# Key products moved ahead of the state products in the delta rule, keys scaled by the decay on their copy, inverse read from turned copies, and the projection's squares on ScalarE

**Profiler page.** One profiled execution on the slowest core, in us unless ns is written; L12 is line 12 of the kernel. 1 busy time (PEld: TensorE's weight loads), 2 busy tenths in 40 slices (PEclk: granted clock), 3 DMA queues, 4 the chain that ended last, 5 costly groups with the idle time before them and its releaser, 6 DMA issues. The chain is left out here.

```text
span 7919.1 us, 109602 instructions
## 1 busy us (share of the span) xinstructions
PE 6293.9 (79%) x35306; PEld 3908.5 (49%) x35306; DVE 4116.9 (52%) x7330; ACT 3144.3 (40%) x6113; POOL 1022.8 (13%) x935
## 2 busy tenths in 40 slices
PE   7777389999978886888888867777747888888876
PEld 4444233333344454445444433333326888888865
DVE  3333576666711111222222268787867777777731
ACT  2222057777732221111111144444435566665631
POOL 0000000000024333000000022222210111111110
PEclk8888689999989998999899988888867888888888
DMA  2122122222223333000100022222233333333334
GB/s 80 68 73 69 40 62 59 59 59 57 48 62 71 63 69 78 32 32 32 47 32 32 24 94 85 89 86 89 85 82 111 115 119 109 115 119 119 109 116 138
DMA packets 683865, 599.76 MB, mean 76 GB/s; under 512 B 264400, under 2 KB 564048, under 8 KB 674656
## 3 DMA queue, kind: packets, MB, share of 16 engines
q1 hardware_dynamic: 644448, 509.31, 21.0%
q0 software_dynamic: 38400, 83.91, 4.5%
q10 hardware_dynamic: 512, 0.53, 0.0%
HBM read 362.79 MB, written 230.82 MB: 75 GB/s over the span
## 5 line engine op out<-in xcount | busy, mean ns | idle before, releaser
L708 DVE TENSOR_REDUCE c_mx<-c_p 128x1 f32<-128x512 f32 (+3 forms) x1216 | 757.3, 659 | 342.1 <-PE c_p L576 177.0
L1407 DVE SCALAR_TENSOR_TENSOR g_y<-g_raw,g_taps,g_y 128x512 f32<-128x512 f32 x960 | 828.5, 929 | 15.7 <-DVEq L1406 7.0
L682 ACT ACTIVATE c_pr<-c_p 128x512 f32<-128x512 f32 (+1 forms) x1216 | 662.9, 577 | 323.6 <-PE c_p L590 201.3
L1308 PE MATMUL g_pP<-g_xT,g_wp 128*128 128x512 f32 x1280 | 638.9, 647 | 20.8 <-DMA g_norm_w<-norm_w 19.0
L574 PE MATMUL c_p<-c_ks,c_qs 96*128 96x512 bf16 (+3 forms) x1536 | 491.7, 342 | 102.1 <-DMA c_ks<-queries_keys 48.2
L590 PE MATMUL c_p<-c_qs,c_ks 120*128 120x512 bf16 (+3 forms) x1536 | 472.2, 331 | 45.1 <-ACT c_pr L682 43.0
L1308 PEld LDWEIGHTS g_pP<-g_xT,g_wp 128*128 128x128 f32 x1280 | 258.3, 208 | 373.0 <-issue 309.4
L1268 POOL TENSOR_TENSOR g_sq<-g_z 128x512 f32<-128x512 f32 x256 | 314.7, 1229 | 944.0 <-ACT g_z L1341 943.7
L574 PEld LDWEIGHTS c_p<-c_ks,c_qs 96*128 96x128 bf16 x1536 | 149.9, 98 | 466.7 <-DVE c_mx L708 290.1
L1760 PE MATMUL j_pS<-j_S,j_kq 128*128 128x64 f32 x1024 | 194.4, 369 | 228.6 <-DVE j_S L2047 227.8
L886 DVE TENSOR_TENSOR e_hid<-e_pU,e_gel 128x512 f32<-128x512 f32 x128 | 88.5, 692 | 528.7 <-PE e_pU L848 396.2
(11 more groups left out here) (312 smaller groups left out, 12776.9 us busy)
## 6 DMA issues: line engine op xcount, KB each, us to landing
delta_keys_queries<-g_z SPq DMA_DIRECT2D x256, 256.0 KB, 2.3
j_kq<-delta_keys_queries SPq DMA_DIRECT2D x64, 1024.0 KB
j_kf<-delta_keys_queries SPq DMA_DIRECT2D x66, 512.0 KB, 4.5
j_al<-alpha SPq DMA_DIRECT2D x66, 512.0 KB, 4.7
queries_keys<-a_parts SPq DMA_DIRECT2D x64, 384.0 KB, 2.4
delta_values<-g_vn SPq DMA_DIRECT2D x16, 1024.0 KB, 4.3
silu_gate<-g_gate_w SPq DMA_DIRECT2D x16, 1024.0 KB, 6.3
j_v<-delta_values SPq DMA_DIRECT2D x64, 256.0 KB
```

What stands on the lines that cost most here:

```text
L682: act.activation(pr[:, u % RING, 0:nh * width], p2[:, u % 3, 0:nh * width], AF.Exp).then_inc(exp_done, 1)
L708: dve.tensor_reduce(mx[:, h:h + nh, q, c // W], p1[:, turns1[u] % 2, 0:nh * width].rearrange("p (j n) -> p j n", j=nh), AX.X, ALU.max).the ...
L1308: mm = pe.matmul(pP[:, m % 2], wp[:, k, m, :], xT[:, s, k, :], start=k == 0, stop=k == K2 - 1)
L1407: dve.scalar_tensor_tensor(y[:, m % 4], raw[:, m % 4, tap:C + tap], taps[:, m, tap:tap + 1], y[:, m % 4], ALU.mult, ALU.add).then_inc(tile ...
```

**Old kernel.**

| what | value |
| --- | --- |
| time, median of three | 7920.14 us |
| profiled execution: time, span | 7920.61 us, 7919.1 us |
| mean granted clock of TensorE | 0.864 |
| busy over the span: PE, DVE, ACT, POOL | 79%, 52%, 40%, 13% |
| L1407 taps on DVE, 128x512 | x960, 929 ns each |
| L1268 squares on POOL, 128x512 | x256, 1229 ns each |
| L1341 silu on ACT, 128x512 | x320, 628 ns each |
| L1876 decay-scaled `ud` on ACT, 128x64 (5950 to 7500 us) | x456, 339 ns each; eight of one turn 1.75 us |
| PE at L1760 waiting for `S` (5950 to 7500 us, 57 turns) | 218.9 us |

**Computes.**

```python
q = _causal_dw_conv_silu(x @ Wq, conv_q).reshape(bsz, seq_len, H, KD)   # H 8, KD 128
k = _causal_dw_conv_silu(x @ Wk, conv_k).reshape(bsz, seq_len, H, KD)
v = _causal_dw_conv_silu(x @ Wv, conv_v).reshape(bsz, seq_len, H, VD)   # VD 64
q = _l2norm(q)     # needs the sums of squares over KD
k = _l2norm(k)
def step(state, inp):
    q_t, k_t, v_t, a_t, b_t = inp
    retained = jnp.einsum('bhvk,bhk->bhv', state, k_t)
    a4 = a_t[..., None, None]
    b4 = b_t[..., None, None]
    rk = retained[..., None] * k_t[:, :, None, :]
    vk = v_t[..., None] * k_t[:, :, None, :]
    state = a4 * (state - b4 * rk) + b4 * vk
    o_t = jnp.einsum('bhvk,bhk->bhv', state, q_t)
    return (state, o_t)
```

**Modification.** In the projection the squares leave GpSimd for ScalarE, one block behind the silu, and TensorE's sums follow one block later. In the delta rule TensorE makes the key products of `front` before it waits for the state, and their transposes before the solve's products; the state update follows the output products directly. The decay to the chunk's end is multiplied into the keys as they are copied from PSUM, and the copy `ud` disappears. ScalarE copies the next turn's inverse blocks before the blocks of `c4`. On VectorE the decay scan moves from the end of the turn before to the head of a turn, and the products with `dT` and the sum over `oo` move earlier. The inverse reads a transposed `nt` and a transposed copy of a part of `inv` so that its innermost steps are contiguous.

```diff
--- before.py
+++ after.py
@@ -1256,16 +1256,11 @@
...
         def _(pool):
-            pool.sem_inc(squared, MQK)
             with pool.Fori(0, B) as b:
...
                     pool.dma_start(xT[:, s], xt[b, s]).then_inc(x_in[s], 16)
-                    for m in range(MQK):
-                        pool.wait_ge(z_ready, this(n, M, m + 1))
-                        pool.wait_ge(summed, this(n, MQK, (m - 8) // 4 * 4 + 4))
-                        pool.tensor_tensor(sq[:, m % 8], z[:, m % 4], z[:, m % 4], ALU.mult).then_inc(squared, 1)
@@ -1307,8 +1302,8 @@
                         mm.then_inc(p_made, 1)
-                        if m >= 7 and m % 4 == 3:
-                            sums(pe, n, m - 7)
+                        if m >= 8 and m % 4 == 0:
+                            sums(pe, n, m - 8)
                         if m == 2:
@@ -1321,13 +1316,14 @@
                             mm.then_inc(g_made, 1)
+                    sums(pe, n, MQK - 4)
                     for v in range(MV):
...
         def _(act):
-            for q, per in ((p_copied, M), (z_ready, M), (v_copied, MV), (g_silu, T), (ab_ready, 1), (nsq_ready, 1), (sums_copied, 1)):
+            for q, per in ((p_copied, M), (z_ready, M), (v_copied, MV), (g_silu, T), (ab_ready, 1), (nsq_ready, 1), (sums_copied, 1), (squared, MQK)):
                 act.sem_inc(q, per)
@@ -1340,6 +1336,12 @@
+            def square(act, n, m):
+                act.wait_ge(z_ready, this(n, M, m + 1))
+                act.wait_ge(summed, this(n, MQK, (m - 8) // 4 * 4 + 4))
+                act.activation(sq[:, m % 8], z[:, m % 4], AF.Square).then_inc(squared, 1)
             def copy_v(act, n, v):
@@ -1360,6 +1362,8 @@
                             silu(act, n, m - 3)
+                        if 4 <= m < MQK + 4:
+                            square(act, n, m - 4)
                         if m == 5:
@@ -1753,6 +1757,14 @@
                 s, t, f, fs = b % 2, (b + 1) % 2, (b + 1) % B, b % 2
+                if front:
+                    pe.wait_ge(f_in[fs], fills(c, b, 8, 48))
+                    pe.wait_ge(na_ready, this(n + 7, 1))
+                    for h in range(H):
+                        mm = pe.matmul(pA[:, h // HG, (h % HG) * P:(h % HG + 1) * P], kf[:, fs, h, :], kf[:, fs, h, :], start=True, stop=True)
+                        if h % HG == HG - 1:
+                            mm.then_inc(kk_made, 1)
                 if body:
@@ -1764,14 +1776,6 @@
-                if front:
-                    pe.wait_ge(f_in[fs], fills(c, b, 8, 48))
-                    pe.wait_ge(na_ready, this(n + 7, 1))
-                    for h in range(H):
-                        mm = pe.matmul(pA[:, h // HG, (h % HG) * P:(h % HG + 1) * P], kf[:, fs, h, :], kf[:, fs, h, :], start=True, stop=True)
-                        if h % HG == HG - 1:
-                            mm.then_inc(kk_made, 1)
                 if next1:
@@ -1791,6 +1795,13 @@
+                if front:
+                    for g in range(2):
+                        pe.wait_ge(at_ready, this(n + 8, 2, g + 1))
+                        for h in range(HG):
+                            mm = pe.transpose(pA[:, g, h * P:(h + 1) * P], at[:, g * HG + h, :], ident[:])
+                        mm.then_inc(at_turned, 1)
                 if body:
@@ -1807,13 +1818,6 @@
-                if front:
-                    for g in range(2):
-                        pe.wait_ge(at_ready, this(n + 8, 2, g + 1))
-                        for h in range(HG):
-                            mm = pe.transpose(pA[:, g, h * P:(h + 1) * P], at[:, g * HG + h, :], ident[:])
-                        mm.then_inc(at_turned, 1)
                 if next1:
@@ -1827,6 +1831,10 @@
                     mm.then_inc(o_made, 1)
+                    pe.wait_ge(kn_ready, this(n, 1))
+                    for h in range(H):
+                        mm = pe.matmul(pS[:, 0, h * V:(h + 1) * V], kn[:, s, h, :], u[:, h, :], start=True, stop=True)
+                    mm.then_inc(s_made, 1)
@@ -1835,13 +1843,6 @@
-                if body:
-                    pe.wait_ge(ud_ready, this(n, 1))
-                    pe.wait_ge(kn_ready, this(n, 1))
-                    for h in range(H):
-                        mm = pe.matmul(pS[:, 0, h * V:(h + 1) * V], kn[:, s, h, :], ud[:, h, :], start=True, stop=True)
-                    mm.then_inc(s_made, 1)
                 if next1:
@@ -1869,12 +1870,8 @@
                     act.wait_ge(o_made, last(n, 1))
+                    act.wait_ge(s_made, last(n, 1))
                     act.copy(flat(u[:]), pS[:, 0]).then_inc(u_ready, 1)
-                    act.wait_ge(pt_ready, this(n, 1))
-                    act.wait_ge(s_made, last(n, 1))
-                    for h in range(H):
-                        cp = act.activation(ud[:, h], pS[:, 0, h * V:(h + 1) * V], AF.Copy, scale=dend[:, s, h:h + 1])
-                    cp.then_inc(ud_ready, 1)
@@ -1893,21 +1890,14 @@
                     act.copy(flat(q64[0:64]), pX[0:64]).then_inc(q64_ready, 1)
+                    act.wait_ge(pt_ready, this(n + 1, 1))
                     for g in range(2):
                         act.wait_ge(kn_turned, this(n + 1, 2, g + 1))
-                        cp = act.copy(flat(kn[:, t, g * HG:(g + 1) * HG]), pB[:, g])
+                        for h in range(g * HG, g * HG + HG):
+                            cp = act.activation(kn[:, t, h], pB[:, g, (h % HG) * P:(h % HG + 1) * P], AF.Copy, scale=dend[:, t, h:h + 1])
                     cp.then_inc(kn_ready, 1)
...
                     act.copy(X[0:64, t, :, 64:128], pQ[0:64].rearrange("p (h n) -> p h n", h=H)).then_inc(x64_ready, 1)
-                if front:
-                    act.wait_ge(na_ready, this(n + 8, 1))
-                    if b % 4 == 0:
-                        act.wait_ge(inv_taken, this(c * 2 + b // 4 + 1, 1))
-                    for r in range(4):
-                        rows = slice(r * Q, r * Q + Q)
-                        cp = act.copy(c4[rows, :, b % 4, :].rearrange("p j h -> p h j"), na[rows, b, :, rows])
-                    cp.then_inc(c4_ready, 1)
@@ -1919,6 +1909,15 @@
                     cp.then_inc(blocks_ready, 1)
+                if front:
+                    act.wait_ge(na_ready, this(n + 8, 1))
+                    if b % 4 == 0:
+                        act.wait_ge(inv_taken, this(c * 2 + b // 4 + 1, 1))
+                    for r in range(4):
+                        rows = slice(r * Q, r * Q + Q)
+                        cp = act.copy(c4[rows, :, b % 4, :].rearrange("p j h -> p h j"), na[rows, b, :, rows])
+                    cp.then_inc(c4_ready, 1)
@@ -1955,32 +1954,36 @@
             def inverse_8(c, b):
                 dve.wait_ge(c4_ready, this(c * B + (b // 4) * 4 + 7, 1))
-                dve.transpose(flat(nt[:]), c4[:].rearrange("p j t h -> p (j t h)")).then_inc(inv_taken, 1)
+                dve.transpose(nt[:].rearrange("p i j -> p j i"), c4[:].rearrange("p j t h -> p j (t h)")).then_inc(inv_taken, 1)
                 dve.wait_ge(inv_taken, this(c * 2 + b // 4 + 1, 1))
                 for i in range(1, 8):
-                    mult_sum(strided(inv, i, [[8 * Q + 8, 4], [Q, i]]), strided(nt, i, [[8 * Q + 8, 4], [0, i], [Q, i]]),
+                    mult_sum(strided(inv, i, [[8 * Q + 8, 4], [Q, i]]), strided(nt, i * Q, [[8 * Q + 8, 4], [0, i], [1, i]]),
                              strided(inv, 0, [[8 * Q + 8, 4], [Q, i], [1, i]]), [4, i, i])
-                for a in (0, 16):
-                    mult_sum(strided(half, 0, [[1, 8], [8, 8]]), strided(nt, a * Q + a + 8, [[1, 8], [0, 8], [Q, 8]]),
+                dve.tensor_copy(turned_inv[:, :, 0:8].rearrange("p (a i) m -> p a i m", a=2), strided(inv, 8 * Q + 8, [[16 * Q + 16, 2], [1, 8], [Q, 8]]))
+                for k, a in enumerate((0, 16)):
+                    mult_sum(strided(half, 0, [[1, 8], [8, 8]]), strided(nt, (a + 8) * Q + a, [[Q, 8], [0, 8], [1, 8]]),
                              strided(inv, a * Q + a, [[0, 8], [Q, 8], [1, 8]]), [8, 8, 8])
-                    mult_sum(strided(inv, a * Q + a + 8, [[1, 8], [Q, 8]]), strided(inv, (a + 8) * Q + a + 8, [[1, 8], [0, 8], [Q, 8]]),
+                    mult_sum(strided(inv, a * Q + a + 8, [[1, 8], [Q, 8]]), strided(turned_inv, k * 128, [[16, 8], [0, 8], [1, 8]]),
                              strided(half, 0, [[0, 8], [8, 8], [1, 8]]), [8, 8, 8])
...
-                mult_sum(strided(half, 0, [[1, 16], [16, 8]]), strided(nt, 16, [[1, 16], [0, 8], [Q, 16]]),
+                dve.tensor_copy(turned_inv[:], strided(inv, 16 * Q + 16, [[1, 16], [Q, 16]]))
+                mult_sum(strided(half, 0, [[1, 16], [16, 8]]), strided(nt, 16 * Q, [[Q, 16], [0, 8], [1, 16]]),
                          strided(inv, 0, [[0, 16], [Q, 8], [1, 16]]), [16, 8, 16])
-                mult_sum(strided(half, 8 * 16, [[1, 16], [16, 8]]), strided(nt, 8 * Q + 16, [[1, 16], [0, 8], [Q, 8]]),
```

(38 more changed lines are left out.)

**After the run.** Change in run time: -2.9%.

The kernel after takes 7697.15 us (median of four, 7679.33 to 7702.2) beside 7920.25 us for the kernel before on the same chip: a ratio of 0.9712, 95% interval 0.9695 to 0.9729, or 223 us less. The profiled execution took 7694.16 us with a span of 7692.6 us.

A forecast was written before the change was run, and what follows sets the result against it. The delta rule was taken as bound alternately by VectorE and by serial products with waits, the projection by VectorE slowed by GpSimd. Delta rule 240 us and projection 160 us off 7920 gave 7520 us, range 7370 to 7680.

The forecast's parts named there:

- Delta rule, 15 us in each four turns: Delta rule: four turns fall from 109 us to about 94, 15 us x 16 = 240 us.
- The base of that sum, 27.2 us for a turn: Delta rule before the change: a turn takes about 27.2 us, from 1550 us for 57 turns.
- My 94 us for four turns: Delta rule after the change: four turns take about 94 us instead of 109.
- Key products in the gap ahead of the state: Delta rule, TensorE: 3.28 us of key products move into its 5.2 us of standing before the state is added.
- The state add 3 to 4 us sooner in a turn without inverse work: Delta rule: in a turn without inverse work the state add should come 3 to 4 us sooner.
- `ud` off the path from solve to state: Delta rule: the change takes 1.75 us of `ud` copies out of the path from solve to state.
- Contiguous inverse: Delta rule, VectorE: contiguous reads save perhaps 2 us in four turns.
- Projection: Projection: up to 220 us of VectorE time comes back; 10 us for each of 16 tiles, 160 us, gained.
- below the others: Projection, ScalarE: 256 squares add 160 us to 596 busy of 1240, so it stays below the other engines.
- The strongest way to the other side, two function tables: Projection, ScalarE: different tables for silu and square cost some 500 us, ending near 8000 us; slower overall given 0.04.

**Why the prediction was right in direction and too large.**

The kernel gained 223 us, from 7920 to 7697 us; I forecast 7520 us, with 7680 as the upper bound. The largest part, 128 us, came from the projection, where GpSimd no longer runs beside VectorE. The delta rule gave about 99 us: the new order and the contiguous inverse filled idle time of TensorE, and the same products ran 22 us longer. One part of the change, the state's products moved ahead of the 64-wide join, cost 45 to 50 us of the gain. The single parts don't add up, since each was measured with the others in place.

- **Delta rule, 15 us in each four turns: wrong, and the largest error (240 us forecast, 99 measured).** The sum took a gain from the turns and let no turn pay for it. Measured from one state add (the addition on VectorE that completes a turn's state) to the next, four turns fell from 102.6 to 95.0 us. Three kinds of turn gave nearly 13 us together, and the turn with the small inverses took 5.2 back.

- **The base of that sum, 27.2 us for a turn: wrong.** I divided a stretch of 1550 us by 57 turns. That stretch began with turns that have no state work, so its first 75 us or so hold no full turn; measured, a turn took 25.6 us. My 94 us for four turns after the change is near the measured 95.0 us by luck: a base too high by 6 us and a gain too high by 7 us cancel.

- **Key products in the gap ahead of the state: right.** With the key products, their transposes and VectorE's order put back together, the kernel took 7838.9 us instead of 7697.2, so this order is worth 142 us beside the rest. TensorE's idle time in the stage fell from 302 to 181 us.

- **The state add 3 to 4 us sooner in a turn without inverse work: that turn gained more, and the next one paid.** It fell from 23.2 to 17.8 us, and the next one grew from 26.4 to 31.6 us. In the order before, TensorE made the state's products while ScalarE copied the 64-wide join. With the state's products ahead of the join it stands 0.76 us in each turn. Moving those products back behind the join, and nothing else, gave 20.9 and 27.5 us for the two turns and brought the kernel from 7697.2 to 7652.2 us.

- **What those products cost: the clock, which the sum left out.** With the products back behind the join TensorE stood longer in the stage (210 against 181 us) but was busy for 1355 us instead of 1434 us with the same products, at a granted clock of 0.85 instead of 0.81. So the 49 us of the stage come from products that ran at the upper level. In the turn with the small inverses, in groups of the slow kind, the level fell to 1.2 GHz at the start. Sixteen key products then took 3.78 us (2.05 at 2.4 GHz), sixteen state products 3.52 (1.97) and the query products 3.62 us, all in a row. That turn took 32.8 us at a mean granted clock of 0.74 there, and 30.0 us at 0.88 in the quick groups. In the latter it is still longer than the 27.5 us with the products moved back, so the clock isn't all of it. The same 0.76 us stood elsewhere without a fall of the clock, so the gap alone doesn't decide. That the place of the products does is shown; by what exactly the clock falls stays open. From 6646 to 6654 us TensorE was busy for all 8.00 us at a granted clock of 0.50, and from 6656 us on it had 1.00. The Trainium skill (TensorE: Matmul & The Clock Gate, "What's actually happening") says that "activity releases the throttle". The trace agrees only in part: the level did rise under work, but full occupation by these products didn't bring it back at once, and the measurement decides.

- **`ud` off the path from solve to state: no gain.** I counted its 1.75 us. With the decay put back on the solve's result and the products behind the join the kernel took 7658.8 us, against 7652.2 us with the decay on the keys' copy and the same place: 7 us, within the spread. A likely reason, not tested apart, is that TensorE had the joins and transposes to do meanwhile. The keys' copy also grew, from two of 580 ns to eight of 363 ns issued in 2.13 us.

- **Contiguous inverse: right, too small.** I gave it 2 us in four turns. With the inverse alone put back the kernel took 7775.9 us, 79 us more, or about 5 us in four turns. A product over 2048 elements took 3718 ns with an innermost step of 32 elements on one input and 2280 ns with a step of one. The Trainium skill (SBUF — State Buffer, "Door 1: The DMA port swizzle (why `[64,N]` ≈ `[32,N]`)") says that accesses which leave a 16-byte line each time lose bandwidth, four fp32 elements fitting in one; the trace agrees in direction.

- **Projection: right in mechanism, 160 us predicted, 119 us in the trace and 128 us with this part alone.** The taps (VectorE's convolution steps) gave back 178 us of VectorE's busy time (828.5 to 650.3 us). With GpSimd squaring a tile that nobody reads, the taps went from 746 back to 954 ns on average and the kernel from 7793.3 to 8005.7 us: contention is shown, and worth 212 us. The Trainium skill (SBUF — State Buffer, "SBUF: two separate sides") says that VectorE, when it reads two SBUF inputs, and a GpSimd instruction that reads SBUF lock one shared port pair for a whole instruction; the trace agrees, since a tap and the spare squares read SBUF, no instruction waits for the squares, and single taps took 1549 ns while the median stayed at 746. The mis-sized term is ScalarE. I had it "below the others" by its busy share, but its queue is in order: a square stands ahead of the next block's copies, and VectorE's idle time ahead of a block rose from 182 to 288 us. With GpSimd loaded in both cases the kernel with the squares on ScalarE took 84 us more, of which an estimated 23 us are slower taps.

- **The strongest way to the other side, two function tables: didn't happen.** A square took 627 ns beside silus of 631 ns, and no idle time and no table load stands before it.

**What to carry to other kernels.**

When an operation moves to an engine that has idle time, look at what waits behind it in that engine's queue; a busy share of 50% says nothing about the 60 to 84 us that the move cost here. When a turn gets shorter, measure the whole period: moving the state's products ahead of a short hand-over to ScalarE made one turn 3.1 us shorter and the next 4.1 us longer. Set TensorE's busy time for the same products beside its idle time: here the better kernel stood idle for longer, and won by the clock. Take the base of a per-turn sum from one event to the same event a period later, not from a stretch divided by a count.

**What was not expected of the hardware.**

- GpSimd's elementwise work with results that nobody reads made the whole kernel 212 us slower: VectorE's two-input operations took 954 ns on average instead of 746.
- TensorE ran at 1.2 GHz through nearly back-to-back work: from 6638 to 6655 us it was busy 16.14 of 17 us with a granted clock of 0.52.
- Two turns with the same work, both with TensorE busy nearly throughout, took 20.4 us at a granted clock of 0.70 and 15.1 us at 0.99.

```profile
6645.00:6660.00 15.00, 15.00 (x158) 14.63 (x158) 9.03 (x13) 7.09 (x14) 2.31 (x4) 0.65 0.57 191
6664.00:6680.00 16.00, 15.24 (x92) 15.02 (x91) 9.15 (x12) 10.43 (x22) 2.31 (x4) 0.57 0.45 131
6638.00:6655.00 17.00, 16.14 (x90) 15.56 (x92) 14.53 (x18) 10.22 (x22) 2.31 (x4) 0.52 0.48 156
6646.00:6654.00 8.00, 8.00 (x39) 8.00 (x39) 6.67 (x9) 4.04 (x7) 2.01 (x3) 0.50 0.78 243
```

These are stretches of the kernel after: the stretch, its length, the busy time of PE, PEld, DVE, ACT and POOL, PE's granted clock, DMA share and GB/s. What ends such a phase was not tried, and neither was ScalarE's new order of copies alone, which every kernel of the experiments on the delta rule kept.
